# GpSimd's query rotation placed behind VectorE's in a two-layer attention and expert kernel

## The chip, the core and the metric

The kernel is one launch on one core of a Trainium2 chip (trn2). The metric is the time of that launch on the device in microseconds (us). PE is TensorE, DVE is VectorE, ACT is ScalarE, POOL is GpSimd, SP is SyncE.

## What is computed

Eight batch rows of 256 tokens with 128 features go through four blocks, each followed by a layer norm. The first is the one that matters here: an attention over 96 selected keys per query with 8 heads. The rotated part of a query is a softplus, turned by a position angle:

```python
query_r = _pope((c_q @ W_qr).reshape(B_, L_, N_HEAD, D_ROPE), angles_q[None, :, None, :])
def _pope(x, angles):
    cos, sin = (jnp.cos(angles), jnp.sin(angles))
    mu1, mu2 = jnp.split(jax.nn.softplus(x), 2, axis=-1)
    return jnp.concatenate([mu1 * cos - mu2 * sin, mu1 * sin + mu2 * cos], axis=-1)
```

The angle of a key depends on its rank in the selection. For the 64 local ("near") keys the rank follows from the position. For the 32 others ("far" keys) it comes from an index score and a top-k. The kernel therefore turns each query twice: once for near keys and once for far keys. The other blocks are a mixture of 8 experts with a shared one, a pair of small attentions (global, then local), and a gated pair of dense layers.

## The kernel before, in words

A row of 256 tokens is two query tiles of 128. For each engine a string of letters, `ORDER`, gives the fixed sequence in which steps of several streams are issued: `e` (the early stage of a row, its second query tile, and the experts of an older row), `q` (the 16 units of the first attention), `l` (the two small attentions and the last block), and on PE also `f` and `t`, which are filler matmuls of no use to the result. Rows overlap: while row 4 is in `queries`, row 5 is in `early_stage` and row 3 in `later`. Every engine works its own string in order, and semaphores tie the strings together. Nothing overtakes a waiting instruction on its engine.

A query tile `t` of row `r` takes these steps:

- PE projects the queries into a bank (`project_queries`, L593). DVE caps them in `q_low` (L1336), ACT takes Exp and Ln (L1023, L1025) and copies the latent part into `q_near_t` and `q_far_t` (L1030, L1031). DVE then makes the final softplus, `q_low` (L1340), and signals `qsoft_ok`.
- DVE turns the queries for near keys in `near_queries`: three multiplications through `turn_queries` (L443, L444, L445) into `q_turn`, and one addition (L1343) into `q_near_t`. It then signals `qn_ok`.
- POOL turns the same `q_low` for far keys in `turn_far`: the same three multiplications (L443 to L445) into `q_turn_f` and two additions (L520) into `q_far_t`. It then signals `qf_ok`. No DMA is issued by POOL.
- PE transposes the eight heads of `q_near_t` (L605) after `qn_ok`, then the eight heads of `q_far_t` (L605) after `qf_ok`. ACT copies both out (L1041) as `q_near` and `q_far`. For tile 0 the index scores (L673) follow on PE once ACT has copied `q_far`.

This happens 16 times, for 8 rows of 2 tiles. POOL's other instructions are 48 small powers (L513) for norms.

Behind `near_queries` DVE's string goes on with the softmax of a unit (L1431, L1433), the far keys' product (L1414), and steps of the small attentions: for tile 0 L1557 to L1564, for tile 1 L1542 to L1553, then the one-hot tiles (L1402, L1404) and the `q_terms` and `k_terms` copies (L434, L449) for which PE waits at L879.

Of the kernel before, what the change touches and what calls it, by code (L numbers as in the profile page):

```python
# [98 lines left out]
def layers(nc, x, consts, w, out, where):  # L99
# [3 lines left out]
    with ctx:  # L103
# [8 lines left out]
        def c(name, rows=P):  # L112
            return cst[0:rows, where[name][0]:where[name][1]]
# [198 lines left out]
        qsoft_ok = signal("qsoft_ok", 2)  # L312
        qf_turned = signal("qf_turned", 2)
        qn_ok = signal("qn_ok", 2)
# [104 lines left out]
        def run(engine, stages):  # L419

            left = {name: [stages[stage](r) for stage, r in parts if stage in stages] for name, parts in STREAMS.items()}
            for name in ORDER[engine]:
                while next(left[name][0], "end") == "end":
                    left[name].pop(0)
            assert all(next(rest, "end") == "end" for parts in left.values() for rest in parts), engine
# [12 lines left out]
        def turn_queries(engine, dst, k, t):  # L438
            half = ROPE // 2

            def tab(lo, n):
                return turns_t[:, k, t, None, lo:lo + n].broadcast_to([P, H0, n])
            engine.tensor_tensor(dst[:, 0], q_low[:], tab(0, ROPE), ALU.mult)  # L443
            engine.tensor_tensor(dst[:, 1, :, 0:half], q_low[:, :, half:ROPE], tab(ROPE, half), ALU.mult)  # L444
            return engine.tensor_tensor(dst[:, 1, :, half:ROPE], q_low[:, :, 0:half], tab(ROPE + half, half), ALU.mult)  # L445
# [64 lines left out]
        @block.gpsimd  # L510
        def _(pool):
            def rsqrt(dst, src):
                return nc.gpsimd.tensor_tensor(dst, src, c("power"), ALU.pow)  # L513

            def turn_far(r, t):
                pool.wait_ge(qsoft_ok.sem, qsoft_ok.at(r, t + 1))
                turn_queries(nc.gpsimd, q_turn_f, 1, t).then_inc(qf_turned.sem, 1)
                pool.wait_ge(qf_turned.sem, qf_turned.at(r, t + 1))
                for i in range(2):
                    last = nc.gpsimd.tensor_tensor(q_far_t[:, :, i * ROPE:(i + 1) * ROPE], q_turn_f[:, 0],  # L520
                                                   q_turn_f[:, 1], ALU.add)
                last.then_inc(qf_ok.sem, 1)

            def early_stage(r):
                turn_far(r, 0)
                yield

            def second_tile(r):
                turn_far(r, 1)
                yield  # L530

            def queries(r):
                pool.wait_ge(a_var.sem, a_var.at(r))
                if r == 0:
                    pool.wait_ge(loaded, ALL)
                rsqrt(rstd[:, 0], var_e[:, 0]).then_inc(a_rstd.sem, 1)
                yield

            def experts(r):
                pool.wait_ge(b_var.sem, b_var.at(r))  # L540
                rsqrt(rstd[:, 1], var_e[:, 1]).then_inc(b_rstd.sem, 1)
                yield

            def later(r):
                for a in range(2):
                    pool.wait_ge(ms_ok.sem, ms_ok.at(r, a + 1))
                    rsqrt(rsx[:], msx[:]).then_inc(rs_ok.sem, 1)
                    yield
                pool.wait_ge(c_var.sem, c_var.at(r))
                rsqrt(rstd[:, 2], var_e[:, 2]).then_inc(c_rstd.sem, 1)  # L550
                yield
                pool.wait_ge(d_var.sem, d_var.at(r))
                rsqrt(rstd[:, 2], var_e[:, 2]).then_inc(d_rstd.sem, 1)
                yield

            run("POOL", {"early": early_stage, "tile1": second_tile, "queries": queries, "experts": experts, "later": later})
# [1209 lines left out]
```

## Time and profile before

| | |
|---|---|
| time, median of 3 runs | 1038.5 us (1036.65 to 1039.09) |
| the profiled execution: its time, its span | 1038.59 us, 1036.8 us |
| PE busy | 983.6 us, 95% |
| VectorE busy | 753.7 us, 73% |
| ScalarE busy | 568.5 us, 55% |
| GpSimd busy | 87.7 us, 8% |
| one row in the steady part (start of a far rotation of tile 0 to the next) | 114.0 to 114.4 us |

The span is the time from the first to the last instruction on the core. The 1.8 us between it and the run's time lie outside the instructions. A busy PE is not a PE at its peak: its fillers count as busy, and the ends of matmuls are modelled.

### The profile page before, as it was taken

The numbers are of one execution on the slowest core, as the hardware profiler recorded it, in microseconds if no ns is written. First come the engines' busy times: TensorE is split into PE (matmuls) and PEld (weight loads), VectorE is DVE, ScalarE is ACT, GpSimd is POOL, SyncE is SP. The second block draws the span as 40 slices with busy tenths as digits, with TensorE's granted clock in tenths as the row PEclk, the third lists the DMA queues.
The fourth block names the chain that finished last, engine by engine and source line by source line (L and its number), as shares of the span: only waits on it lengthen the run. The fifth ranks groups of instructions, "written<-read, shape, count | busy, mean of one in ns | idle before, by whom it ended". The sixth has DMA issues, their size and how long they took to land.

```text
span 1036.8 us, 20812 instructions
## 1 busy us (share of the span) xinstructions
PE 983.6 (95%) x7459; PEld 637.8 (62%) x7459; DVE 753.7 (73%) x2756; ACT 568.5 (55%) x1452; POOL 87.7 (8%) x132
## 2 busy tenths in 40 slices
PE   6779899999999999999999999999999999999996
PEld 3446567556766666566765676566765676566553
DVE  2666776788688967988698968887698866486343
ACT  4355444866266744865466736775476624562541
POOL 0111100110010101110011001010011000000000
PEclk9969989999999999999999999999999998999998
DMA  7010200020000200020002000020002000000000
GB/s 217 16 62 2 83 0 2 2 83 1 2 6 20 65 1 6 4 80 1 2 7 73 11 1 6 17 68 1 2 7 77 1 2 6 1 1 1 6 1 6
DMA packets 12461, 24.65 MB, mean 24 GB/s; under 512 B 4109, under 2 KB 9070, under 8 KB 10822
## 3 DMA queue, kind: packets, MB, share of 16 engines
q1 hardware_dynamic: 11702, 22.87, 7.1%
q8 instruction: 60, 0.98, 0.4%
q10 hardware_dynamic: 656, 0.44, 0.2%
q14 instruction: 43, 0.35, 0.1%
HBM read 22.12 MB, written 1.18 MB: 22 GB/s over the span
## 4 chain that ended last, share of the span: by engine, by line
PE 65%; DVE 24%; issue 5%; ACT 4%; DMA 1%; DVEq 0%; POOL 0%; ACTq 0%; POOLq 0%
PE ps L703 7%; PE ps L827 6%; PE ps L807 5%; PE ps L996 4%; PE ps L808 4%; PE ps L715 3%; PE ps L919 3%; PE ps L752 3%; PE ps L908 3%; PE ps L738 3%; PE ps L721 3%; PE ps L901 2%; PE ps L605 2%; PE ps L755 2%; DVE q_terms L434 1%
## 5 line engine op out<-in xcount | busy, mean ns | idle before, releaser
L996 PE MATMUL ps<-hide,ident_b 128*128 128x303 bf16 x1179 | 180.2, 297 | 2.8 <-DVE neg_top L1424 2.8
L996 PEld LDWEIGHTS ps<-hide,ident_b 128*128 128x128 bf16 x1179 | 110.9, 99 | 52.7 <-issue 9.6
L1193 ACT ACTIVATE pr<-ps 128x512 f32<-128x512 f32 x160 | 86.8, 595 | 33.6 <-PE ps L908 31.7
L1097 ACT ACTIVATE probs<-sc,neg_top 128x208 f32<-128x208 f32 (+1 forms) x128 | 56.6, 442 | 82.5 <-DVE neg_top L1424 82.0
L513 POOL TENSOR_TENSOR rstd<-var_e,cst 128x2 f32<-128x2 f32 x32 | 22.3, 697 | 745.3 <-DVE var_e L1300 745.3
L1107 ACT ACTIVATE probsT<-ps 128x384 f32<-128x384 f32 x96 | 47.0, 489 | 64.1 <-PE ps L738 64.0
L1424 DVE CUSTOM_DVE_ANT_0 sc<-ps,cst 128x208 f32<-128x208 f32 (+1 forms) x128 | 43.9, 343 | 45.4 <-PE ps L721 35.2
L807 PE MATMUL ps<-xfT,w 128*128 128x256 f32 x224 | 72.2, 404 | 0.3 <-DVE hid L1481 0.3
L1143 ACT ACTIVATE th<-ps 128x256 f32<-128x256 f32 x112 | 42.2, 382 | 49.3 <-PE ps L808 47.8
L808 PE MATMUL ps<-xfT,w 128*128 128x256 f32 x224 | 67.5, 383 | 0.0
L1414 DVE TENSOR_TENSOR got<-ps,rank_turn 96x512 f32<-96x512 f32 x96 | 65.3, 680 | 2.2 <-PE ps L703 2.1
L1480 DVE SCALAR_TENSOR_TENSOR th<-th,ps 128x256 f32<-128x256 f32 x112 | 46.9, 419 | 25.1 <-ACT th L1143 24.3
L827 PE MATMUL ps<-w,hid 128*128 128x128 f32 x448 | 63.2, 286 | 0.0
L827 PEld LDWEIGHTS ps<-w,hid 128*128 128x128 f32 x448 | 53.8, 191 | 8.7 <-issue 6.9
L715 PE MATMUL ps<-keysT,q_near 64*128 64x80 f32 (+1 forms) x256 | 58.3, 308 | 0.0
L752 PE MATMUL ps<-probsT,lat_win 80*32 80x128 f32 (+1 forms) x256 | 52.4, 287 | 2.2 <-ACT probsT L1107 1.9
L703 PE MATMUL ps<-hot_low,k_split 128*96 128x512 bf16 x192 | 54.2, 391 | 0.0
L807 PEld LDWEIGHTS ps<-xfT,w 128*128 128x128 f32 x224 | 39.2, 191 | 17.7 <-DVE hid L1481 8.0
L1481 DVE SCALAR_TENSOR_TENSOR hid<-th,ps 128x256 f32<-128x256 f32 x112 | 47.1, 421 | 3.8
L715 PEld LDWEIGHTS ps<-keysT,q_near 64*128 64x128 f32 x256 | 38.5, 188 | 16.4 <-issue 8.4
L1433 DVE TENSOR_SCALAR probs<-probs,inv_total 128x208 f32<-128x208 f32 (+1 forms) x128 | 43.7, 342 | 4.5
L808 PEld LDWEIGHTS ps<-xfT,w 128*128 128x128 f32 x224 | 43.1, 192 | 6.1
(268 smaller groups left out, 2036.8 us busy)
## 6 DMA issues: line engine op xcount, KB each, us to landing
hot_low<-idx_dram SPq DMA_DIRECT2D x8, 1024.0 KB, 4.9
hot_high<-idx_dram SPq DMA_DIRECT2D x8, 512.0 KB, 7.1
hot_first<-idx_dram SPq DMA_DIRECT2D x8, 384.0 KB, 3.2
w<-in_w SPq DMA_DIRECT2D x3, 896.0 KB
xa<-in_x SPq DMA_DIRECT2D x8, 128.0 KB, 6.7
out<-fin SPq DMA_DIRECT2D x8, 128.0 KB, 1.8
cst<-in_consts SPq DMA_DIRECT2D x1, 378.0 KB
wpj<-in_wpj SPq DMA_DIRECT2D x1, 352.0 KB
```

The source lines that it names most:

```text
L703: last = nc.tensor.matmul(ps[0:FE, GATH, :], k_split[0:rows, r % 2, k, kt, :], hot[0:rows, col:col + UQ * NR], start=(i == 0), stop=(i == ...
L715: last = nc.tensor.matmul(ps[:, SCO, 0:n], q_near[:, u, :], keysT[:, r % 2, ws(u):ws(u) + n], start=True, stop=True)
L752: last = nc.tensor.matmul(o, lat_win[0:n, r % 2, w, :], pt[0:n, 0, :], start=True, stop=(u < UF), skip_group_check=True)
L807: nc.tensor.matmul(bank[:, 0:S], w1[:, k, :], xfT[:], start=True, stop=True)
L808: nc.tensor.matmul(bank[:, S:2 * S], w2[:, k, :], xfT[:], start=True, stop=True).then_inc(up_ps.sem, 1)
L827: last = nc.tensor.matmul(ps[:, B0, t * D:(t + 1) * D], hid[:, b, t * P:(t + 1) * P], w3[:, b, :], start=(b == NGB and t == 0), stop=(b == ...
L996: nc.tensor.matmul(ps[:, bank, free:free + 3 * n], ident_b[:], hide[:, 0, None, 0:n].broadcast_to([P, 3, n]), start=True, stop=True)
L1097: nc.scalar.activation(probs[:, u % 2, 0:n], sc[:, u % 2, 0:n], ACT.Exp, bias=neg_top[:, u % 2:u % 2 + 1], scale=-1.0, accum_out=total[:, ...
L1107: nc.scalar.activation(probsT[:, u % 2].rearrange("p k n -> p (k n)"), ps[:, TRN, 0:3 * P], ACT.Copy).then_inc(pt_ok.sem, 1)
L1193: nc.scalar.activation(pr[:, i % PRS, :], ps[:, C0 + i % 2, :], ACT.Exp, scale=SCALE1)\
L1414: V.tensor_tensor(got[:, u % 2].rearrange("f k (q n) -> f (k q) n", n=NR), ps[0:FE, GATH, :].rearrange("f (q n) -> f q n", n=NR), rank_tur ...
L1481: V.scalar_tensor_tensor(hid[:, k, :], th[:, k % 2], 0.5, bank[:, S:2 * S], ALU.mult, ALU.mult).then_inc(hid_ok.sem, 1)
```

## The change

`turn_far` on GpSimd waits for another semaphore. It waited for the softplus queries (`qsoft_ok`), which VectorE signals just before it starts its own rotation. It now waits for the end of VectorE's rotation (`qn_ok`). No instruction is added or removed, and nothing is reordered within an engine.

```diff
             def turn_far(r, t):
-                pool.wait_ge(qsoft_ok.sem, qsoft_ok.at(r, t + 1))
+                pool.wait_ge(qn_ok.sem, qn_ok.at(r, t + 1))
                 turn_queries(nc.gpsimd, q_turn_f, 1, t).then_inc(qf_turned.sem, 1)
                 pool.wait_ge(qf_turned.sem, qf_turned.at(r, t + 1))
                 for i in range(2):
```

## Rows read from the trace of the kernel before

**Rows 1.** The page, part 4: shares of the chain that ended last.
```profile
PE 65%; DVE 24%; issue 5%; ACT 4%; DMA 1%; DVEq 0%; POOL 0%; ACTq 0%; POOLq 0%
```

**Rows 2.** Three stretches (us): each engine's busy time, granted clock, DMA share, GB/s.
```profile
82.00:127.00 45.00, 42.47 (x385) 28.09 (x382) 33.66 (x111) 25.07 (x59) 6.78 (x10) 1.00 0.14 46
127.00:140.00 13.00, 11.00 (x40) 7.71 (x40) 8.53 (x41) 4.11 (x15) 0.70 (x1) 0.74 0.04 11
418.00:532.00 114.00, 112.46 (x881) 73.56 (x880) 92.68 (x342) 68.86 (x181) 10.92 (x17) 1.00 0.07 21
```

**Rows 3.** The chain in order of time, row 4: start, length, piece.
```profile
421.81 1.01 PE ps L605 x8
...
450.01 0.43 DVE pre L1447
```

**Rows 4.** Timeline at tile 0 of row 4: start, us, engine, line, operands, count, idle before.
```profile
417.88 0.42 DVE L443 TENSOR_TENSOR q_turn<-q_low,turns_t 128x256 f32<-128x256 f32 x1
417.92 0.96 POOL L443 TENSOR_TENSOR q_turn_f<-q_low,turns_t 128x256 f32<-128x256 f32 x1 [4.96 <-DVE q_low L1340]
418.22 0.81 DVE L444 TENSOR_TENSOR q_turn<-q_low,turns_t 128x128 f32<-128x128 f32 x1
...
419.53 0.56 DVE L1343 TENSOR_TENSOR q_near_t<-q_turn 128x256 f32<-128x256 f32 x1
419.89 1.50 POOL L520 TENSOR_TENSOR q_far_t<-q_turn_f 128x256 f32<-128x256 f32 x2
...
420.20 1.03 PE L605 MATMUL ps<-cst,q_near_t 128*64 128x128 f32 x8
...
421.75 1.08 PE L605 MATMUL ps<-cst,q_far_t 128*96 128x128 f32 x8
...
425.14 0.52 PEld L673 LDWEIGHTS ps<-idxT 64*128 64x128 f32 x8 [0.50 <-ACT q_far L1041]
```

**Rows 5.** VectorE's rotation, all 16 tiles: ns minimum/median/maximum, first and last start.
```profile
L444 DVE TENSOR_TENSOR q_turn<-q_low,turns_t x16: 810/814/819, 28.0 to 796.9; 128x128 f32<-128x128 f32 x16
L445 DVE TENSOR_TENSOR q_turn<-q_low,turns_t x16: 539/541/543, 28.7 to 797.6; 128x128 f32<-128x128 f32 x16
```

**Rows 6.** VectorE operations of the same shapes elsewhere: busy us, mean ns, idle before.
```profile
L1605 DVE TENSOR_TENSOR x<-x 128x256 f32<-128x256 f32 x8 | 3.4, 425 | 0.3
...
L1360 DVE TENSOR_TENSOR k_mul<-k_feat,turns_t 128x128 f32<-128x128 f32 x8 | 2.3, 292 | 0.3
```

**Rows 7.** GpSimd's additions in tile 1 of row 0 (as rows 5).
```profile
L520 POOL TENSOR_TENSOR q_far_t<-q_turn_f x2: 714/750/785, 63.0 to 63.8; 128x256 f32<-128x256 f32 x2
```

**Rows 8.** Timeline of VectorE beside them (as rows 4).
```profile
64.14 0.17 DVE L1431 RECIPROCAL inv_total<-total 128x1 f32<-128x1 f32 x1 [0.63 <-ACT probs L1097]
```

**Rows 9.** Timeline at tile 1 of row 4 (as rows 4).
```profile
455.81 1.47 POOL L520 TENSOR_TENSOR q_far_t<-q_turn_f 128x256 f32<-128x256 f32 x2
...
456.16 1.03 PE L605 MATMUL ps<-cst,q_near_t 128*64 128x128 f32 x8 [0.28 <-DVE q_near_t L1343]
456.58 1.05 DVE L1542 TENSOR_TENSOR ro<-pj 128x320 f32<-128x320 f32 x1
...
457.62 1.08 PE L605 MATMUL ps<-cst,q_far_t 128*96 128x128 f32 x8
```

**Rows 10.** PE's waits behind that, in its timeline (as rows 4).
```profile
460.25 2.77 PE L996 MATMUL ps<-hide,ident_b 128*128 128x303 bf16 x20 [0.46 <-DVE neg_top L1424]
...
467.60 0.40 PE L879 MATMUL ps<-ident_b,k_terms 128*128 128x128 bf16 x4 [0.44 <-DVE k_terms L449]
```

**Rows 11.** Timeline at tile 1 of row 1 (as rows 4).
```profile
119.94 1.50 POOL L520 TENSOR_TENSOR q_far_t<-q_turn_f 128x256 f32<-128x256 f32 x2
...
121.84 0.42 PE L605 MATMUL ps<-cst,q_far_t 128*96 128x128 f32 x2
...
129.00 0.69 PE L589 MATMUL ps<-cst,x 128*128 128x128 f32 x2 [2.67 <-DVE x L1304]
```

**Rows 12.** Timeline at tile 0 of row 2 (as rows 4).
```profile
194.77 1.48 POOL L520 TENSOR_TENSOR q_far_t<-q_turn_f 128x256 f32<-128x256 f32 x2
...
197.71 1.14 PE L605 MATMUL ps<-cst,q_far_t 128*96 128x128 f32 x8
```

## The prediction

> **What bounds the kernel now.** I read the page's chain first. PE carries 65% of it and VectorE 24%; GpSimd carries none [rows 1]. So GpSimd is never the last to finish today, and the question is how much room it has. A steady row shows the same: 114.00 us, of which PE is busy 112.46 [rows 2]. An engine that stands idle 1.5 us in 114 has almost nowhere to take up a delay. The chain in order of time then says where PE is the bound. PE's far transposes at 421.81 are a piece of it, and the chain stays on PE until it passes to VectorE at 450.01 [rows 3], for the norm, tile 1's near rotation and the small attention behind it. It comes back to PE at 467.60, where PE waits 0.44 us for `k_terms` [rows 10]. Tile 0 of a row thus lies in a stretch that PE bounds, tile 1 in one that VectorE bounds.
>
> Last I read the two rotations side by side [rows 4]. VectorE's runs from 417.88 to 419.53 + 0.56 = 420.09, which is 2.21 us. GpSimd's train of five instructions runs from 417.92 to 419.89 + 1.50 = 421.39, which is 3.47 us. PE starts the near transposes at 420.20 and the far ones at 421.75, only 0.36 us after GpSimd ends. That margin decides the case.
>
> **Part 1: VectorE's rotation gets shorter.** Its L444 and L445 are equal in shape and take 814 and 541 ns [rows 5]. A multiplication of that shape elsewhere takes 292 ns, and one of 128x256 takes 425 [rows 6]. L1343 takes 0.56 us where 0.425 would do [rows 4, 6]. The excess belongs to GpSimd's work beside it: L444 ends at 419.03, 0.15 us after GpSimd's L443 ends at 417.92 + 0.96 = 418.88 [rows 4], which is a wait until the other engine's instruction is over and then the streaming of 128 elements. With GpSimd held back, the rotation is shorter by 0.52 + 0.25 + 0.14 = 0.91 us, so it takes 1.30 us. In tile 0 nobody can use this, since PE comes to the near transposes from its own fillers without a wait [rows 4]. In tile 1 PE waits 0.28 us for it [rows 9], but the far transposes behind it decide.
>
> **Part 2: GpSimd starts later.** It now starts 0.04 us after VectorE's L443. It will start when that rotation ends at 417.88 + 1.30 = 419.18. I add 0.08 us for the hand-off, an estimate a little above that 0.04. The start moves from 417.92 to 419.26, by 1.34 us. On GpSimd's own queue only its five instructions and the small powers stand behind the new wait. In tile 1 the next of them comes 50 us later, so nothing else is late.
>
> **Part 3: how long the train is when it stands alone.** The trace never shows the whole of it alone, so I bound it. Above: no faster than now, 3.47 us, because in its new place it runs beside other VectorE work that contends in the same way. L1542 (320 elements) already takes 1.05 us beside the train's tail [rows 9], where the 425 ns of 256 elements would scale to about 0.53 [rows 6]. Below: in row 0 the shortest of the L520s took 714 ns [rows 7], with VectorE idle for 0.63 us until 64.14 beside it [rows 8]. If the two L520s fall from 1.50 to 1.43, L443 with equally many elements from 0.96 to 0.71, and each half-size instruction by half of that saving, the train is 3.47 - 0.07 - 0.25 - 0.25 = 2.90 us. I take 3.2, the middle, since the work beside it does not go away. The far queries are then ready 1.34 - (3.47 - 3.2) = 1.07 us later, with bounds of 0.77 and 1.34.
>
> The Trainium skill ("SBUF — State Buffer", section "SBUF: two separate sides") calls the port pair of VectorE and GpSimd an exclusive lock: whichever holds it keeps it for the whole instruction and the other fully blocks. For VectorE the trace agrees (814 ns against 292). If the rule held for GpSimd as strictly, its train would shrink far more when alone; that is the faster rival below.
>
> **Part 4: the margin, tile by tile.** The hand-off from an engine's last write to PE's first transpose is 0.14 us: VectorE's rotation ends 456.02 in tile 1 (its rows have the pattern of tile 0's) and PE, which waited for it, starts at 456.16 [rows 9]. The free part of tile 0's margin is therefore 0.36 - 0.14 = 0.22 us, and PE's far transposes start 1.07 - 0.22 = 0.85 us later. PE is the bound there, so the row moves with them. A little is taken up at 425.14, where PE's weight loads wait for ACT's copy of `q_far` [rows 4]. ACT does that copy only after the spreading copies of the small attention, so it doesn't move. The matmuls ahead hide all but about 0.1 us of that wait (an estimate from the modelled matmul ends), so 0.75 us are left. This pattern stands in five rows (3 to 7) with margins of 0.34 to 0.36. Row 1 has the same margin without the small attention, so it loses the full 0.85. Row 2 has 197.71 - 196.25 = 1.46 us of room [rows 12] and row 0 has 1.69, so they lose nothing.
>
> Tile 1, rows 2 to 7: GpSimd ends at 455.81 + 1.47 = 457.28 and PE's far transposes start at 457.62 [rows 9], so they come 1.07 - 0.20 = 0.87 us later. But PE then meets two waits for VectorE, 0.46 and 0.44 us [rows 10], and 0.90 us of slack swallow 0.87. VectorE's own side of this stretch gains the 0.91 of part 1 and pays the contention again, on L1433, L1542 and L1549, which are queued behind its rotation. I take it as even; it can't be worse than PE by much, since today's contention is merely moved. So these six tiles cost 0, with bounds of -0.37 (the far queries at their lower bound: 0.53 - 0.90) and +0.24 each.
>
> Tile 1, row 1: the margin is 121.84 - 121.44 = 0.40 us [rows 11] and the loss is 1.07 - 0.26 = 0.81. What follows on PE leads to the norm for which PE waits 2.67 us at 129.00 [rows 11], so the chain moves with it. Tile 1 of row 0 has 2.9 us of room and loses nothing.
>
> **The sum.** 5 x 0.75 + 0.85 + 0.81 + 6 x 0 = 5.4 us. On the profiled run's 1038.59 us (span 1036.8 and 1.8 around it) that is 1044.0 us. This run lies 0.1 above the median of 1038.5, so I make no correction. Lower bounds together: 5 x 0.45 + 0.55 + 0.51 - 6 x 0.37 = 1.1, or 1039.7. Upper: 6 x 1.12 + 1.08 + 6 x 0.24 = 9.2, or 1047.8.
>
> **The rivals.** *Faster.* GpSimd's train may be mostly waiting today. Counting only what each of its instructions took after VectorE's one beside it had ended (about 0.58, 0.32, 0.31, 0.59 and 0.59 us, and one internal hand-off of 0.08), the train alone is 2.47 us. The far queries then come 1.34 - 1.00 = 0.34 late, which is 0.12 past tile 0's margin. Tile 1 gains: PE gets there 0.9 minus 0.14 us earlier and VectorE some 0.5, so six rows gain 0.5 each. The sum is 7 x 0.12 - 6 x 0.5 = -2.2 us, with up to 1.5 more if VectorE's tail is free as well: about 1035.5. It decides from a train under about 2.6 us. The 714 ns against 785 of rows 7 speak against it: an addition that VectorE's instruction overlapped was only 71 ns longer than one left alone. Chance 0.08.
>
> *No change.* PE's delay is taken up in the same row, because PE's waits are partly hidden under modelled matmul ends and VectorE and ACT have slack that only shows once PE is late. The time would be 1038.6, within 0.3% in any case. The 112.46 of 114.00 speak against it, and that no gap of over 0.1 us lies on PE between 421.8 and 450. Chance 0.14, with the lower corner of my own bounds.
>
> *Much slower.* The new idle of 0.85 us per tile could bring PE's clock down. It did fall once in the middle: the granted clock averages 0.74 from 127 to 140 us [rows 2], right behind the 2.67 us gap [rows 11], while waits of 0.5 to 0.6 us before that left 82 to 127 at 1.00 [rows 2]. 0.74 is 6.8 us of 13 at 1.2 instead of 2.4 GHz, at most 3.4 us lost. Six rows would cost 20 us: 1064. Chance 0.03.
>
> **How the numbers follow.** The late far queries hold 0.75, of them nearly all above 1041.6. This kernel's measurements can tell about 0.3% (3.1 us) from no change. Slower by more: 0.72 + 0.03 + a little = 0.76. Within: 0.16. Faster: 0.08. The range takes in my bounds and reaches down to the case without change: 1039.0 to 1048.5.
>
> **What would show it.** In the trace of the changed kernel: L444 and L445 on VectorE near 292 ns and the rotation at 1.3 us; GpSimd's L443 at 0.7 to 0.8 us, starting 1.3 us later against VectorE's L443; the train between 2.9 and 3.5 us. PE's L605 on `q_far_t` should carry a wait released by POOL's L520 in 13 of 16 tiles, and a steady row should be 114.8 us. The waits before L996 and L879 in tile 1 should be gone or nearly so. L1433, L1542 and L1549 (tile 1) and L1557 (tile 0) should be longer. It is wrong if the train is under 2.6 us, or if the far transposes wait and a row is still 114.0 us long.

## The result: slower by 1.6%, more than half of it at half clock

| | before | after |
|---|---|---|
| time, median | 1037.58 us (4 runs, 1035.58 to 1039.09) | 1054.78 us (4 runs, 1049.65 to 1060.51) |
| ratio | | 1.0157, 95% interval 1.0129 to 1.0185 |
| profiled execution: time, span | 1038.59, 1036.8 us | 1049.65, 1047.8 us |
| GpSimd's train, tile 0 / tile 1 of a steady row | 3.47 / 3.44 us | 3.90 / 3.28 us |

Tiles 0 and 1 are the two query tiles of a row, and a steady row is one of rows 3 to 7. The four times of after are not one level: 1049.65, 1049.70, 1059.85 and 1060.51. Only the first was profiled. The ratios in this document leave out any execution over 1.5% above the fastest of its kernel, which is one, the longest with two additions below.

The chain's shares, page part 4, kernel after (before: [rows 1]):

```profile
PE 59%; DVE 26%; issue 6%; ACT 5%; POOL 3%; DMA 1%; DVEq 0%; ACTq 0%; POOLq 0%
```

GpSimd has come into the chain. The waits of PE (who waited for whom, us in total, times, longest) name the place:

```profile
PE ps L605 <- POOL q_far_t L520: 19.0, 14, 1.6
...
PE ps L879 <- DVE k_terms L449: 2.9, 4, 1.4
```

The kernel before has no wait for GpSimd in that view, and this one for `k_terms`:

```profile
PE ps L879 <- DVE k_terms L449: 5.5, 10, 1.4
```

All of PE's waits for VectorE together went down, from 29.9 to 23.1 us. So the new idle time of PE is spent on GpSimd.

The timeline at tile 0 of row 4, kernel after, answers to [rows 4]:

```profile
417.76 0.42 DVE L443 TENSOR_TENSOR q_turn<-q_low,turns_t 128x256 f32<-128x256 f32 x1
418.10 0.28 DVE L444 TENSOR_TENSOR q_turn<-q_low,turns_t 128x128 f32<-128x128 f32 x1
...
418.62 0.43 DVE L1343 TENSOR_TENSOR q_near_t<-q_turn 128x256 f32<-128x256 f32 x1
...
419.13 0.73 POOL L443 TENSOR_TENSOR q_turn_f<-q_low,turns_t 128x256 f32<-128x256 f32 x1 [6.28 <-DVE q_near_t L1343]
...
420.26 1.04 POOL L445 TENSOR_TENSOR q_turn_f<-q_low,turns_t 128x128 f32<-128x128 f32 x1
420.50 0.47 DVE L1557 TENSOR_TENSOR ro<-ro,rsh 128x320 f32<-128x320 f32 x1
...
421.37 1.65 POOL L520 TENSOR_TENSOR q_far_t<-q_turn_f 128x256 f32<-128x256 f32 x2
421.51 0.93 DVE L1560 TENSOR_TENSOR ro<-ro,parts 128x320 f32<-128x320 f32 x1
...
423.17 1.77 PE L605 MATMUL ps<-cst,q_far_t 128*96 128x128 f32 x8 [1.61 <-POOL q_far_t L520]
```

VectorE's rotation is now 1.29 us long (417.76 to 419.05; it was 2.21) and GpSimd starts 1.37 us after VectorE's first multiplication. Then its train is not shorter but longer than before, because L445 takes 1.04 us where it took 0.50. The kernel before:

```profile
419.31 0.50 POOL L445 TENSOR_TENSOR q_turn_f<-q_low,turns_t 128x128 f32<-128x128 f32 x1
```

PE's far transposes come 5.41 us after VectorE's L443, 1.54 us later than the 3.87 of [rows 4], and PE stands idle for 1.61 us.

Tile 1 of the same row, answering to [rows 9, 10]:

```profile
464.30 1.05 PE L605 MATMUL ps<-cst,q_far_t 128*96 128x128 f32 x8 [1.34 <-POOL q_far_t L520]
...
465.62 3.42 PE L996 MATMUL ps<-hide,ident_b 128*128 128x303 bf16 x25
```

PE waits 1.34 us here, and the 0.46 us wait inside its fillers is gone. From tile 1's rotation to the next tile 0 the rows at clock 1.00 take 78.13 us as before (78.12), so tile 1's gap costs nothing directly.

Now the four steady rows, from one rotation of tile 0 to the next (start and end, length, each engine's busy time, the granted clock, DMA), then the stretch behind the gap of row 4:

```profile
302.50:417.80 115.30, 111.89 (x883) 74.08 (x881) 92.88 (x342) 69.02 (x181) 11.23 (x16) 1.00 0.07 21
417.80:537.60 119.80, 116.38 (x882) 76.97 (x880) 93.03 (x341) 69.06 (x181) 11.23 (x16) 0.96 0.07 20
537.60:653.20 115.60, 111.89 (x883) 74.05 (x881) 92.90 (x342) 68.99 (x181) 11.22 (x16) 1.00 0.07 21
653.20:773.20 120.00, 116.50 (x883) 77.03 (x881) 92.98 (x342) 69.27 (x181) 11.22 (x16) 0.96 0.07 20
...
421.00:423.00 2.00, 0.56 (x6) 0.32 (x4) 1.92 (x3) 2.00 (x11) 1.92 (x3) 1.00 0.00 0
423.00:433.00 10.00, 9.83 (x60) 7.10 (x62) 6.15 (x33) 4.70 (x15) 0.02 (x1) 0.52 0.01 2
```

There are two kinds of rows. With the clock at 1.00 a row takes 1.2 us more than before (115.24 against 114.04 where the starts of VectorE's rotation are compared). In the other kind the clock drops to half, 1.2 instead of 2.4 GHz, right behind the gap and stays there for 10 us, and the row takes 4.6 us more again (119.88). The sum for this execution: 5 x 1.2 for tile 0 of rows 3 to 7, 2 x 4.6 for the two drops, and 0.8 for row 1 make 16.0. Against this, the start-up was 2.1 us shorter, and so was what follows tile 1's rotation in row 7, by 2.8 us: a drop of 6.8 us that before had near 863 us is missing there. 16.0 - 4.9 = 11.1 us, and the spans differ by 11.0.

### The profile page after: what moved, and what is told of

It reads as the page before. It is cut to its first block, busy times and chain, and to the rows that moved or that the text cites. A ratio compares the mean times of both kernels' runs of the same rounds, so it can differ in the third digit from the quotient of the medians.

```text
span 1047.8 us, 20812 instructions
## 1 busy us (share of the span) xinstructions
PE 980.7 (94%) x7459; PEld 641.2 (61%) x7459; DVE 753.5 (72%) x2756; ACT 568.9 (54%) x1452; POOL 88.3 (8%) x132
## 4 chain that ended last, share of the span: by engine, by line
PE 59%; DVE 26%; issue 6%; ACT 5%; POOL 3%; DMA 1%; DVEq 0%; ACTq 0%; POOLq 0%
PE ps L703 6%; PE ps L827 6%; PE ps L807 5%; PE ps L808 4%; PE ps L919 3%; PE ps L908 3%; PE ps L715 3%; PE ps L752 2%; PE ps L996 2%; PE ps L721 2%; PE ps L901 2%; PE ps L738 2%; PE ps L872 2%; PE ps L755 1%; PE ps L961 1%
## 5 line engine op out<-in xcount | busy, mean ns | idle before, releaser
L996 PE MATMUL ps<-hide,ident_b 128*128 128x303 bf16 x1179 | 178.0, 295 | 0.0
```

Source lines behind the costliest of these rows:

```text
L996: nc.tensor.matmul(ps[:, bank, free:free + 3 * n], ident_b[:], hide[:, 0, None, 0:n].broadcast_to([P, 3, n]), start=True, stop=True)
```

## The experiments

Lines in the quoted expectations are those of the kernel before. Where lines were added to a kernel, its rows show numbers that are a few higher.

**One tile at a time.**

```diff
-                pool.wait_ge(qsoft_ok.sem, qsoft_ok.at(r, t + 1))
+                held = t == 0          # second kernel: held = t == 1
+                first_ok = qn_ok if held else qsoft_ok
+                pool.wait_ge(first_ok.sem, first_ok.at(r, t + 1))
```

> The new wait for tile 0 alone; tile 1 waits for the softplus queries as before. Theory A (in tile 0 of rows 3 to 7 the far transposes come 1.6 us late on PE, this costs 1.2 us directly, and behind some of these gaps the granted clock falls to half for about 10 us, which costs 4.6 us more each time): the trace shows both just as with the whole change, and the time is 1048 to 1061 us. Rival B (the loss comes from VectorE and GpSimd getting in each other's way in both tiles alike, with the clock as a bystander): half the loss, 1045 to 1048.

> The new wait for tile 1 alone. Theory A: PE's gap of 1.3 us before the far transposes of tile 1 is there, but PE waited 0.9 us for VectorE a little later anyway, so rows cost nothing and the granted clock stays at 1.00 in rows 3 to 7: 1036 to 1040 us. Rival B: half the loss, 1045 to 1048. Rival C (any new gap of over 1 us on PE brings the clock down): 1045 or more, with low clock behind tile 1.

Tile 0 alone: 1053.15 us (1052.17 to 1053.85), ratio 1.0123 (1.0084 to 1.0161), inside theory A's range. Its trace has the rows of the whole change: 115.26 us at clock 1.00 and 119.83 at 0.96. Tile 1 alone: 1043.92 us (1038.17 to 1049.41), 1.0032 (1.0010 to 1.0054). Two of its rows:

```profile
307.85:421.94 114.09, 112.02 (x882) 73.83 (x881) 92.57 (x342) 68.99 (x181) 11.18 (x16) 1.00 0.07 21
421.94:537.64 115.70, 113.62 (x882) 74.47 (x881) 92.71 (x342) 68.91 (x181) 11.19 (x16) 0.99 0.07 21
```

Where the clock stays up, the gap in tile 1 costs nothing (114.09 us). But in rows 4 to 7 there is a drop of 3.4 us each, about 1 us behind tile 1's gap, worth 1.6 us. The profiled execution is the longest of the ten, so the others may have fewer. Tile 0 carries about four fifths of the loss (1.23 of 1.57%) and tile 1 about one fifth. Theory A missed the low clock in tile 1; rival C foresaw it, but not a time below 1045.

**Lateness alone.** The kernel before, VectorE's rotation contended as ever, with the far queries late in tile 0 of rows 3 to 7:

```diff
                 pool.wait_ge(qf_turned.sem, qf_turned.at(r, t + 1))
+                for i in range(2 if t == 0 and r > 2 else 0):   # the second kernel: 1
+                    nc.gpsimd.tensor_tensor(spare[:, (2 * (r - 3) + i) % 5], q_turn_f[:, 0], q_turn_f[:, 1], ALU.add)
```

> The kernel before, with two more additions of 0.72 us on GpSimd into a spare tile ahead of the two real ones, in tile 0 of rows 3 to 7. VectorE's rotation stays contended as before and keeps its 2.2 us; only the far queries come later, by about 1.45 us. Theory A: PE waits about 1.3 us for them, 1.2 us per row, and the clock falls behind some of these gaps: 1044 us plus 4.6 per fall, so 1044 to 1060, two levels apart by a multiple of 4.6. Rival B (moved contention is what costs): 1037 to 1040.

> The kernel before with one more addition (0.72 us) on GpSimd into a spare tile, in tile 0 of rows 3 to 7. The margin of 0.22 us leaves a gap of about 0.6 us on PE. Theory A: 0.5 us per row, and the clock falls less often than with two additions, where it fell twice in a row and the time was 1059 to 1078: 1041 to 1052 us. Rival (a delay of any size costs the same): as with two. Rival (a gap below 0.8 us never lowers the clock): 1041.5, no low clock in rows 3 to 7.

Two additions: 1058.98, 1068.72 and 1069.36 us, 1.0246 (1.0183 to 1.0309). The fourth execution, 1077.96 us, is the profiled one. Its gap is 1.49 us, much as with the change, and there is a drop of 10.2 us behind each of the five. Three of the four steady rows also have one of 6.8 us, ahead of the next tile 0. The other three executions have no trace, but their mean granted clock is as low (0.944 to 0.958, against 0.946). That is more drops than theory A had.

```profile
435.46 1.05 PE L608 MATMUL ps<-cst,q_far_t 128*96 128x128 f32 x8 [1.49 <-POOL q_far_t L523]
```

```profile
307.40:430.00 122.60, 119.76 (x882) 78.16 (x881) 93.68 (x341) 69.09 (x181) 12.72 (x18) 0.93 0.06 20
430.00:552.70 122.70, 119.86 (x883) 78.20 (x881) 93.87 (x342) 69.12 (x181) 12.74 (x19) 0.93 0.07 20
```

VectorE's rotation is as long as before here, and the loss is larger. So the loss does not need the shortened rotation. But the additions contend with VectorE's later steps too, L1558 and L1560 of the kernel before:

```profile
434.00 0.73 DVE L1561 CAST parts<-ro 128x320 bf16<-128x320 f32 x1
434.76 0.90 DVE L1563 TENSOR_TENSOR ro<-ro,parts 128x320 f32<-128x320 f32 x1
```

They took 0.33 and 0.49 us before. This run alone therefore does not rule out moved contention; what speaks against it is that in the changed kernel PE waits less for VectorE than before. One addition: 1044.80 us (1042.31 to 1047.35), 1.0052 (1.0029 to 1.0075). A gap of 0.7 us, 0.46 us a row directly, and a drop of 3.4 us in each of the four steady rows, in front of the gap and not behind it:

```profile
402.00:407.00 5.00, 5.00 (x28) 3.00 (x28) 4.11 (x18) 3.12 (x11) 0.00 (x0) 0.77 0.00 0
```

From 402 to 407 us PE's records are busy all 5.00 us, and the gap comes at about 423. So a drop need not follow the gap. The time is inside theory A's range, and the rival of no low clock below 0.8 us is out.

**The gap filled.** The whole change, with PE given filler matmuls in front of its wait for the far queries:

```diff
+                for cond, count, bank in ((k == 1 and t == 0 and r > 2, 11, SCO), (k == 1 and t == 1 and r > 1, 9, C0)):
+                    for _ in range(count if cond else 0):
+                        nc.tensor.matmul(ps[:, bank, AW + BW:AW + BW + 303], ident_b[:],
+                                         hide[:, 0, None, 0:101].broadcast_to([P, 3, 101]), start=True, stop=True)
                 pe.wait_ge(ready_q.sem, ready_q.at(r, t + 1))
```

The first kernel has the tile 0 entry alone.

> The whole change, and PE gets 11 more filler matmuls (about 1.56 us) ahead of its wait for the far queries in tile 0 of rows 3 to 7. Lateness stays, the gap is filled. Theory A: PE's wait for GpSimd there is 0.1 us or less, the granted clock stays at 1.00 in rows 3 to 7, each row still takes 115.2 us, and the time is 1038 + 5 x 1.2 + 0.8 = 1044 to 1046 us, in all executions. Rival D (the clock falls for a reason that has nothing to do with this gap): 1049 to 1061 as with the change. Rival B: also 1049 to 1061.

> The whole change with both gaps filled: 11 filler matmuls before PE's wait for the far queries in tile 0 of rows 3 to 7, 9 of them in tile 1 of rows 2 to 7. With tile 0 alone filled it was 1047.8, with 6.8 and 3.4 us at half clock left behind other gaps. Theory A (gaps set the clock, lateness in tile 0 costs 1.2 us per row): no low clock in rows 3 to 7, every such row 115.2 us, 1043.5 to 1046. Rival D (the clock falls without regard to the gaps): 1047 or more.

Tile 0 filled: 1047.84 us (1047.22 to 1049.57), 1.0080 (1.0052 to 1.0107). Both filled: 1047.55 us (1045.12 to 1051.40), 1.0066 (1.0049 to 1.0084). Half of the loss is back although the far queries are as late as before. The drops behind tile 0's gap are gone in both traces, and an undisturbed row takes 115.27 us. The stretch behind tile 0 of row 4, where the change had 0.52 as the clock:

```profile
427.00:437.00 10.00, 9.92 (x98) 6.70 (x98) 8.77 (x43) 7.04 (x21) 0.06 (x1) 1.00 0.00 0
```

But in rows 4 and 5 one drop of 6.8 us and one of 3.4 are left, where no gap is. With tile 0 alone filled there is a third, of 3.4 us, behind a gap in tile 1. The kernel with both filled:

```profile
515.00:520.00 5.00, 5.00 (x43) 3.45 (x43) 3.97 (x18) 3.63 (x7) 0.71 (x1) 1.00 0.01 3
520.00:525.00 5.00, 5.00 (x27) 3.11 (x29) 3.36 (x15) 4.27 (x12) 0.00 (x0) 0.79 0.00 2
525.00:530.00 5.00, 5.00 (x25) 2.42 (x17) 3.55 (x18) 0.00 (x0) 0.69 (x1) 0.52 0.00 0
```

and what PE did as the clock went down:

```profile
519.54 0.61 PE L989 MATMUL ps<-gate_w,xcT 128*128 128x8 f32 x4
520.01 0.68 PE L993 MATMUL ps<-w,xcT 128*128 128x256 f32 x2
520.62 0.69 PE L994 MATMUL ps<-b,ones_row 1*128 1x256 f32 x2
521.24 0.70 PE L993 MATMUL ps<-w,xcT 128*128 128x256 f32 x2
521.87 0.69 PE L994 MATMUL ps<-b,ones_row 1*128 1x256 f32 x2
```

Neither theory fits whole, and by its time alone the kernel with both filled is on the rival's side (1047 or more). The change has a drop behind two of five gaps, tile 0 alone the same, two additions behind five of five. The two filled kernels have none in ten. All six executions with tile 0 filled stay below the fastest of the whole change (1049.57 against 1049.65). So the gap brought on the drops behind it. The drops at the second place have another cause. It lies 14 to 17 us ahead of tile 0, where PE does products of 8 columns and of a single row; the kernels with one and with two additions and the longer row below have drops there too, and the kernels before and after have none there from tile 0 of row 3 to tile 0 of row 7. Whether these products have to do with it is not shown.

**A longer row without a gap.** The kernel before with 8 of these fillers, tile 0 only, no new wait:

> The kernel before with 8 filler matmuls (1.14 us) more on PE in tile 0 of rows 3 to 7, ahead of the far transposes. No new wait, no gap, no change of GpSimd or VectorE: a row is only 1.1 us longer, as with the change. Theory G (gaps on PE are what lowers the clock): no low clock in rows 3 to 7, 1038 + 5.7 = 1044 to 1045 us. Theory S (the clock falls at any weak place of the row that it happens to be judged at, and a longer row moves rows against that judgement; with both gaps filled it fell at 521 us of the span, where PE was busy all the time with the bias matmuls of one row, L987 and L988 here): falls of 3.4 to 6.8 us in some rows in front of tile 0, 1046 to 1049.

1042.16 us (1040.00 to 1043.15), 1.0029 (1.0016 to 1.0042). Rows of 114.74 us at clock 1.00, one of 115.84, and one of 117.62 us with a 6.8 us drop in front of tile 0. The time is less than both theories said, because the 1.14 us of fillers lengthened a row by 0.7, not by the 1.2 of the change. The drop is one that theory G did not allow and S did. Rows longer by 0.7 us bring a drop now and then, but a small part of what the change brings.

**Why the train is longer.** The whole change, with VectorE held until the train is over:

```diff
+                if t == 0 and r > 2:
+                    dve.wait_ge(qf_ok.sem, qf_ok.at(r, t + 1))
```

> The whole change, and VectorE stands still behind its rotation until GpSimd's train is over, in tile 0 of rows 3 to 7. Theory T (the train takes 3.9 us there because VectorE's L1557, L1558 and L1560 take turns with it): the train takes 3.0 to 3.1 us, L445 0.43 instead of 1.04, and PE's gap before the far transposes is 0.8 us instead of 1.6. Rival (the train is as long whatever runs beside it, since GpSimd itself takes that long with q_far_t and the ACT and PE traffic around): 3.9 us and a gap of 1.6. The time isn't the point; VectorE is 3 us later per row.

One execution, 1053.08 us:

```profile
422.22 0.72 POOL L443 TENSOR_TENSOR q_turn_f<-q_low,turns_t 128x256 f32<-128x256 f32 x1 [6.27 <-DVE q_near_t L1345]
...
423.32 0.46 POOL L445 TENSOR_TENSOR q_turn_f<-q_low,turns_t 128x128 f32<-128x128 f32 x1
423.85 1.40 POOL L522 TENSOR_TENSOR q_far_t<-q_turn_f 128x256 f32<-128x256 f32 x2
...
425.87 0.33 PE L737 MATMUL ps<-cst,probs 128*128 128x128 f32 x1 [1.80 <-DVE probs L1437]
```

Alone the train takes 3.03 us and L445 0.46. So 0.87 of the 3.90 us are VectorE's small attention steps. VectorE pays as well: beside GpSimd's additions its L1560 takes 0.93 us, not 0.49.

The Trainium skill ("SBUF — State Buffer", "SBUF: two separate sides") calls the shared ports an exclusive lock, which goes for a whole instruction to whichever of the two engines starts first. The trace agrees that GpSimd can be the one that blocks: L445 ends 0.33 us after VectorE's L1557 beside it (420.97 to 421.30) instead of 0.46 after its own start. It does not agree on who blocks: GpSimd's L445 has the earlier start, 420.26 against 420.50, and yet L1557 takes 0.47 us as it did before. GpSimd's spans are rough, and why is open.

PE's gap did not become 0.8 us as expected; it moved to the probabilities, for which VectorE was now late (1.80 us).

**The clock in the start-up.** The kernel before with 75 fillers in PE's first wait for the one-hot tile (11.7 us):

```diff
+                    if r == 0:
+                        pe.wait_ge(sc_ok.sem, sc_ok.at(r, u))
+                        for _ in range(75):
+                            nc.tensor.matmul(ps[:, SCO, AW + BW:AW + BW + 303], ident_b[:],
+                                             hide[:, 0, None, 0:101].broadcast_to([P, 3, 101]), start=True, stop=True)
                     pe.wait_ge(hot_ok.sem, hot_ok.at(r, 1))
```

> The kernel before with 75 filler matmuls (10.6 us at full clock) in the 11.7 us for which PE waits for the first one-hot tile in row 0. Theory A (a gap on PE brings the granted clock down afterwards): the 20.5 us at half clock behind that wait, from 47 to 68 us of the span, go away or get short, and the time falls by up to half of the part in which PE was busy, 3 to 8 us: 1031 to 1036. Rival (that stretch is bound by other engines, or the clock falls anyway): 1037 to 1040.

1038.45 us (1035.42 to 1039.97), 0.9991 (0.9980 to 1.0002). In the profiled execution the clock from 47 to 60 us is 1.00 and the low stretch behind it shrinks from 20.5 us to two of 6.8 and 3.4. It also has 13.7 us of low clock at 18 us, ahead of the fillers. Over all executions the median of the mean granted clock is 0.984 against 0.977, so about 14 us less were at half clock, and the time is the same. PE now waits 2.2 us for the near queries instead. The rival holds: low clock costs nothing measurable where another engine sets the pace. That is why I count its price only where PE does.

**PE's order made for the change.** In tile 0 of rows 3 to 7, the far transposes (two `e`) behind three steps of the first attention; then also without four fillers; then the same without the new wait:

```diff
-  qffff e q ee qqq e lqeffll
+  qffff e q qqq ee e lqeffll       e10
+  q     e q qqq ee e lqeffll       e11, e12 (no new wait)
+  q     e q qqq ee lqe ffell       e13 (new wait in tile 0 alone), e14 (no new wait); the first index scores later too
```

In e13 and e14 the last filler pair also changes places with the second scores.

> The whole change, and on PE the far transposes of tile 0 in rows 3 to 7 are issued behind the next three steps of the first attention (L715, L721, L703) instead of before them. Those 2.3 us then stand where PE waited 1.6 us. Lateness theory: PE's wait for GpSimd in tile 0 is gone, a row without low clock takes 114.0 to 114.8 us (0 to 0.7 more for the index scores, which need ACT's copies of q_far), and the time is 1038 to 1043. Rival (the lateness is passed on whole, through the index scores): rows of 115.2 us and 1045 or more.

> As the last, and the four filler matmuls (0.6 us) that stand on PE before the near transposes of tile 0 in rows 3 to 7 are left out: the near queries are ready 0.9 us earlier with the change. If the shorter near rotation is worth something to PE, a row takes 113.4 to 114.0 us and the time is 1035 to 1040. Rival (PE then waits for the near queries or for q_far by as much): as the last run.

> The same order and the four fillers left out, but GpSimd starts as in the kernel before. The near queries are ready at the old time, so PE waits 0.6 us for them instead of running fillers: a row takes 114.0 us, 1037 to 1040. If this is as fast as the last run, the change has no worth even with PE's order made for it; if the last run is faster by 2 us or more, it has.

> GpSimd held back in tile 0 alone; in tile 0 of rows 3 to 7 PE's four fillers before the near transposes are left out, the far transposes stand behind L715, L721 and L703, and the first index scores (L673) behind two more steps. If lateness acts only through PE's wait for GpSimd and PE's wait for ACT's q_far, neither gap is there any more and a row without low clock takes 113.4 to 113.8 us: 1034 to 1038. Rival (a third place, such as the ranking on VectorE that waits for the scores, passes it on): 114.0 us or more, 1038 to 1042.

> The same order and fillers left out, GpSimd starting as in the kernel before. PE waits 0.6 us for the near queries, so a row takes 114.0 us: 1037 to 1040. If it is as fast as the last run, the change has no worth in this order either; if the last is faster by 2 us or more, the shorter rotation on VectorE is worth about 0.6 us a row where PE's order lets it act.

| kernel | median us (range) | ratio (interval) | row at clock 1.00 |
|---|---|---|---|
| e10 | 1048.16 (1044.81 to 1052.34) | 1.0076 (1.0047 to 1.0105) | none profiled |
| e11 | 1040.01 (1037.69 to 1042.33) | 1.0011 (0.9996 to 1.0026) | 114.23 |
| e12 | 1041.86 (1040.02 to 1043.37) | 1.0019 (1.0002 to 1.0036) | 114.73 |
| e13 | 1050.01 (1044.48 to 1053.61) | 1.0118 (1.0098 to 1.0138) | 115.78 |
| e14 | 1050.81 (1048.26 to 1051.80) | 1.0109 (1.0091 to 1.0126) | none profiled |

In e10 PE's wait for GpSimd in tile 0 is gone and one of 0.73 us stands before the index scores:

```profile
431.44 1.08 PE L607 MATMUL ps<-cst,q_far_t 128*96 128x128 f32 x8
433.25 0.69 PE L675 MATMUL ps<-idxT 64*128 64x96 f32 x8 [0.73 <-ACT q_far L1043]
```

That wait looks like the lateness handed on through ACT's copy. But e12, which has this order and not the new wait, shows it too:

```profile
429.56 0.69 PE L673 MATMUL ps<-idxT 64*128 64x96 f32 x8 [0.73 <-ACT q_far L1041]
```

So these 0.73 us come from the order of PE, not from GpSimd. Each steady row of e10 has a drop of 3.4 us. Less the 1.3 to 1.6 us that such a drop cost above, its row of 116.00 us would be 114.4 to 114.7 (an estimate), inside the 114.0 to 114.8 of the lateness theory; the time is not.

e11 against e12 gives the change its worth where the order suits it: the row is 0.5 us shorter with the new wait than without, where e12's PE waits 0.61 us for the near queries. The medians differ by 1.9 us, just under the 2 us that were asked for, and the two intervals overlap. Both rows and both times lie above what was expected, and e11 does not beat the kernel before. Moving the scores too (e13) brought the next wait:

```profile
427.88 0.40 PE L881 MATMUL ps<-ident_b,k_terms 128*128 128x128 bf16 x4 [1.50 <-DVE k_terms L449]
```

Without the new wait (e14) it is shorter:

```profile
430.70 0.40 PE L879 MATMUL ps<-ident_b,k_terms 128*128 128x128 bf16 x4 [0.57 <-DVE k_terms L449]
```

The third place of the rival was the small attention's `k_terms`, which PE now reaches too early. The wait is 0.93 us longer with the new wait of GpSimd. Of that, 0.6 us is what PE no longer waits for the near queries ahead of it; the rest, about 0.3, is VectorE being later, worked out and not measured alone. Both kernels miss their expectations by 8 us and more in the median, and e14 has drops of 3.4 or 6.8 us in its steady rows though GpSimd is not held back in it. The profiled execution of e13 has the gap of 1.5 us in every steady row and no drop in any, from tile 0 of row 3 to tile 0 of row 7:

```profile
304.02:767.55 463.53, 448.40 (x3506) 293.05 (x3505) 371.58 (x1365) 276.16 (x721) 45.55 (x64) 1.00 0.07 21
```

It took 1044.48 us. The other four took 1049.41 to 1053.61, with a mean granted clock of 0.968 to 0.978 against its 0.982; where it was lower is not known, as they have no trace. A gap of this length thus need not be followed by a drop, which the two of five in the change show too. What decides it stays open. No kernel of this study beats the kernel before.

## Why the prediction was wrong

It said 1044.0 us and a range up to 1048.5. The time is 1054.78.

- **Part 1, VectorE's rotation: right.** 1.30 us predicted, 1.29 measured; 292 ns predicted for L444, 0.28 us measured.
- **Part 2, GpSimd's start: right.** 1.34 us predicted, 1.37 measured.
- **Part 3, the train: the first step that failed.** I took 3.2 us with 3.47 as the upper bound, because in its new place the train "runs beside other VectorE work that contends in the same way". In tile 0 of the steady rows it took 3.90. The work beside it contends more: L1557 and L1560 read two SBUF tiles of 320 elements each, VectorE's own rotation had 256 and 128. Being slower than now was not in the bounds. Alone it took 3.03 us, near my lower bound of 2.90. In tile 1 it took 3.28, inside the bounds.
- **Part 4, the margin: right in kind, mis-sized by part 3.** The far transposes were to come 0.85 us later and came 1.54 us later. A steady row was to lose 0.75 and lost 1.2, so 0.34 us was taken up where I had 0.10. Tile 1 of rows 2 to 7 was to cost 0, and directly it does: 78.13 us to the next tile 0 against 78.12. With tile 1 alone, however, drops came in rows 4 to 7. Row 1's tile 0 lost 0.79 (0.85 predicted). The 0.81 for its tile 1 did not come: that stretch took 74.78 us against 74.83, with 3.4 us of low clock in it instead of 6.8. With tile 1 alone, and 6.8 us as before, it lost 0.57 (75.40). The lower bound for tile 1 has a slip: by the margin of 0.20 it is 0.57 - 0.90 = -0.33, not -0.37.
- **The sum without the clock** would have been 1.2 instead of 0.75 in five rows: 1038.6 + 6.0 + 0.8 = 1045.4, inside the range.
- **"Much slower", the rival at 0.03: the second step that failed, and the larger one.** I argued that waits of 0.5 to 0.6 us had left the clock at 1.00, and took a gap of 0.85 for equal to them. The real gap was 1.6 us, and after two of five such gaps in the profiled execution the clock went down, for 10.2 us and 4.6 us of time each. I had priced a drop at 3.4 us at most, from a 6.8 us one, and put one in every row. The two executions at 1060 us are a further 10 us up, which is two more drops of that size. They have no trace, but their mean granted clock (0.960 and 0.964, against 0.971 and 0.975) makes 76 to 85 us at half clock against 52 to 61, about the 20 us that two drops need.
- **Not foreseen at all:** drops at a second place, ahead of tile 0, in kernels whose rows are longer. What decides whether a gap is followed by a drop is open as well, so a sum from the rows of the kernel before could not have come to 1054.78.
- **"Faster" and "no change"** are out. The train is not mostly waiting: 3.03 us alone, where that rival needed 2.6 or less.

## What to carry to other kernels

An engine that carries 0% of the chain can still have a margin of only 0.2 us, so when its start is moved, price its work beside what will then run next to it, and let the bound go above today's value. When PE is the bound and a change opens a gap on it, the direct cost can be the smaller part. Here 1.2 us a row was direct and a single drop of the clock behind the gap cost 4.6 us more, so fillers in the gap gave half of the loss back although nothing became earlier.

## What the runs showed of the hardware that I had not expected

- GpSimd's half-size multiplication took 0.46 us alone, 0.50 beside VectorE's of 128 elements, 0.70 and 1.04 beside those of 320.
- The granted clock fell with PE's records 5.00 us busy in 5.00 us and no gap, while PE ran products of 8 columns and of one row. It stayed at 1.00 in an execution with a gap of 1.5 us in every steady row.
- Executions of one kernel with such gaps differ by 10 to 11 us (1049.65 to 1060.51 for the change, 1058.98 to 1069.36 with two additions).
- About 14 us more of full clock, from the start-up, were worth nothing measurable (0.9991, 0.9980 to 1.0002).
